# Gated linear attention with a sandwich of layer norms: the attention half of one kernel rewritten

## What was changed

Queries are no longer padded: each head's 64 rows of keys and queries go through a matmul of their own, over 64 partitions, with half the columns. Queries and keys lie side by side in one tile `Z`, so that at each level one VectorE operation multiplies the first blocks' keys and the second blocks' queries; GpSimd does none of these. The diagonal is a level of block size 0, merged under a mask like the others, and the token-major projections of queries and keys are gone; the squared key norms come from small matmuls of squared keys by a selector of heads. One merge serves both pairs of a half. States are 64 wide instead of 128. The layer norms are applied by ScalarE in place of VectorE. The second half's values, states and outputs (phase "p") are done beside the first levels of the next group.

```diff
-            Q0 = sbuf(att, "Q0", [P, 2, 2, GT])
-            Q = sbuf(att, "Q", [P, NP_, 2, GT])
-            K = sbuf(att, "K", [P, NP_, GT])
...
+            Z = sbuf(att, "Z", [P, NP_, 2, ZW])
+            Q0 = sbuf(att, "Q0", [P, 2, GT])
+            KSQ = sbuf(att, "KSQ", [P, 2, GT])
...
+            def apply(row, src, dst):
+                for t in range(NT):
+                    last = nc.scalar.activation(dst(t), src(t), ACT.Identity, scale=RSA[:, row, t:t + 1], bias=NBA[:, row, t:t + 1])
+                return last
...
+            def run_products(p, sz):
+                src = AL[:, p, :] if sz == 1 else TT[:, p, T_AT[sz]:T_AT[sz] + GT // sz]
+                return src.rearrange("p (m two) -> p two m", two=2)
+            def run_of_tile(p, t):
+                return TT[:, p, T_AT[P] + t:T_AT[P] + t + 1]
+            def halves(p, sz):
+                both = Z[:, p, :, :].rearrange("p x w -> p (x w)")[:, sz:sz + 2 * (ZW - sz)].rearrange("p (x w) -> p x w", x=2)[:, :, 0:GT]
+                return both.rearrange("p x (m two s) -> p x m two s", two=2, s=sz)[:, :, :, 0, :]
+            def queries(p, h, cols):
+                return Z[h * DH:(h + 1) * DH, p, 0, cols]
+            def keys(p, h, cols):
+                return Z[h * DH:(h + 1) * DH, p, 1, cols]
...
+            BESIDE = {(0, 0): [("r", "p0"), ("r", "p1"), ("w", "p0")],
+                      (0, 1): [("w", "p1"), ("kv", "p")],
+                      (0, 2): [("k", 2), ("q", 2), ("a", 2)],
+                      (0, 3): [("f", "p"), ("k", 3)],
+                      (0, 4): [("s", 1), ("q", 3), ("a", 3)],
+                      (0, 5): [("o", 0), ("v", 0)],
+                      (0, 6): [("o", 1), ("v", 1)],
+                      (0, 7): [("t", 0), ("v", 2), ("v", 3)],
+                      (1, 0): [("r", "a0"), ("r", "a1"), ("w", "a0")],
+                      (1, 1): [("w", "a1"), ("kv", "a")],
+                      (1, 2): [("k", 4), ("a", 4)],
+                      (1, 3): [("f", "a"), ("a", 5)],
+                      (1, 4): [("q", 4), ("k", 5)],
+                      (1, 5): [("q", 5), ("s", 2)],
+                      (1, 6): [("x", 0)],
+                      (1, 7): [("l", 0)]}
+            TAILING = [("r", "b0"), ("r", "b1"), ("w", "b0"), ("w", "b1"), ("kv", "b"), ("f", "b")]
+            STEPS = [(c, l) for c in range(2) for l in range(NL)]
...
+                            elif kind == "s":
+                                pe.wait_ge(s.act_evac, evac("k", 2 * n + 1))
+                                for j in range(2):
+                                    for t in range(NT):
+                                        last = nc.tensor.matmul(bank[:, t * 4 + 2 * j:t * 4 + 2 * j + 2], KSQ[:, j, t * P:(t + 1) * P], SELH[:, :],
+                                                                start=True, stop=True)
+                            elif kind == "kv":
+                                c = half_of(n)
+                                pe.wait_ge(s.act_evac, evac("r", n + "1"))
+                                for j in range(2):
+                                    for t in range(kv_tiles(n)):
+                                        for h in range(2):
+                                            head = (2 * c + j) * 2 + h
+                                            last = nc.tensor.matmul(bank[h * DH:(h + 1) * DH, (j * NT + t) * DH:(j * NT + t + 1) * DH],
+                                                                    KTOK[:, j, t, h * DH:(h + 1) * DH], V[:, t, head * DH:(head + 1) * DH],
+                                                                    start=True, stop=True)
+                                last.then_inc(s.kv_done, 1)
+                                return
...
                         def level(c, l, i):
-                            p, sz = 2 * c + i, LEVELS[l]
-                            if l == 1:
+                            p, sz, bank = 2 * c + i, LEVELS[l], L[l % 2]
+                            if l == 0:
                                 if c:
-                                    pe.wait_ge(s.s_step, NT * (i + 1))
+                                    pe.wait_ge(s.act_evac, max(evac("k", p), evac("q", p)))
+                            elif l == 1:
+                                if c:
                                     pe.wait_ge(s.q_one, i + 1)
                             else:
-                                if l == 2:
-                                    pe.wait_ge(s.q_two, 2 * c + i + 1)
-                                else:
-                                    pe.wait_ge(s.q_upv if i else s.q_up, uq(c, l - 1))
-                                pe.wait_ge(s.k_up, up(c, l - 1, i))
-                                if 2 < l < BLOCKS + 2:
-                                    pe.wait_ge(s.merged, mg(c, l - 2, i))
-                                elif l >= BLOCKS + 2:
-                                    pe.wait_ge(s.placed, pl(c, l - 2, i))
+                                pe.wait_ge(s.up, up(c, l - 1, i))
+                            if c and l < 2:
+                                pe.wait_ge(s.placed, pl(0, l + BLOCKS))
+                            elif l >= 2:
+                                pe.wait_ge(s.merged, mg(c, l - 2))
                             for t in range(NT):
-                                k = K[:, p, t * P:(t + 1) * P]
-                                q = Q[:, p, :, t * P:(t + 1) * P]
-                                at = BANK[l] * GT
-                                if l < BLOCKS:
-                                    for b in range(0, P, CB):
-                                        last = nc.tensor.matmul(L[i][b:b + CB, at + t * CB:at + (t + 1) * CB], k[:, b:b + CB],
-                                                                q[:, :, b:b + CB].rearrange("p h (m two s) -> p h m two s", two=2, s=sz)[:, :, :, 1, :],
-                                                                start=True, stop=True)
-                                    continue
-                                for b in range(0, P, 2 * sz):
-                                    last = nc.tensor.matmul(L[i][b:b + sz, at + 2 * t * sz:at + 2 * (t + 1) * sz], k[:, b:b + sz],
-                                                            q[:, :, b + sz:b + 2 * sz], start=True, stop=True)
+                                for b in range(0, P, CB if l < BLOCKS else 2 * sz):
+                                    for h in range(2):
+                                        if l == 0:
+                                            cols = slice(t * P + b, t * P + b + CB)
+                                            out = bank[b:b + CB, h, (i * NT + t) * CB:(i * NT + t + 1) * CB]
+                                            last = nc.tensor.matmul(out, keys(p, h, cols), Q0[h * DH:(h + 1) * DH, i, cols], start=True, stop=True)
+                                        elif l < BLOCKS:
+                                            cols, n = slice(t * P + b, t * P + b + CB), CB // 2
+                                            out = bank[b:b + CB, h, (i * NT + t) * n:(i * NT + t + 1) * n]
+                                            seconds = queries(p, h, cols).rearrange("p (m two s) -> p m two s", two=2, s=sz)[:, :, 1, :]
+                                            last = nc.tensor.matmul(out, keys(p, h, cols), seconds, start=True, stop=True)
+                                        else:
+                                            n, of = P // 2 // sz, b // (2 * sz)
+                                            out = bank[b:b + sz, h, (i * NT + t) * sz:(i * NT + t + 1) * sz]
+                                            last = nc.tensor.matmul(out, keys(p, h, slice(t * P + b, t * P + b + sz)),
+                                                                    queries(p, h, slice(t * P + b + sz, t * P + b + 2 * sz)), start=True, stop=True)
                             last.then_inc(s.lv_done, 1)
...
+                        for c, l in STEPS:
+                            for i in range(2):
+                                level(c, l, i)
+                            for it in plan[c, l]:
+                                beside(it)
+                        if final:
+                            for it in TAILING:
+                                beside(it)
...
-                        def last_update(c, i):
-                            p = 2 * c + i
-                            act.wait_ge(s.lv_done, lv(c, NL - 1, i))
-                            for t in range(NT):
-                                q = Q[:, p, :, t * P + DH:(t + 1) * P]
-                                last = nc.scalar.activation(q, q, ACT.Copy, scale=run_products(p, DH)[:, t, 0:1])
-                            last.then_inc(s.q_last, 1)
...
-                        def own_keys(tiles):
-                            for t in tiles:
-                                v.wait_ge(s.act_evac, evac("n", t))
```

(149 more changed lines are left out.)

612 lines of the change are left out of this document (249 added, 363 removed).

## What the kernel has to compute

```python
def _L0_attn_ref(x, Wq, Wk, Wv, Wa, ba, Wo, gamma, beta):
    xn = (x - mu) / jnp.sqrt(var + LN_EPS) * gamma + beta
    q = heads(xn @ Wq)                 # 8 heads of 64
    k = heads(xn @ Wk)
    v = heads(xn @ Wv)
    alpha = jax.nn.sigmoid(heads(xn @ Wa + ba))
    k = k / jnp.maximum(knorm, NORM_EPS)
    def step(S, inp):
        q_t, k_t, v_t, a_t = inp
        S = a_t[..., None] * S + k_t[..., None] * v_t[..., None, :]
        o_t = jnp.einsum('bhji,bhj->bhi', S, q_t)
        return (S, o_t)
    _, outs = lax.scan(step, S0, (q, k, v, alpha))
    out = jnp.moveaxis(outs, 0, 1).reshape(Bx, Tx, D_INNER) @ Wo
    return out + residual
x = x + _layernorm(_L0_attn_ref(_layernorm(x), ...))
x = x + _layernorm(_L0_ffn_ref(_layernorm(x), ...))
```

## Baseline

| what | value |
|---|---|
| median of three runs | 1834.37 us (1829.94 to 1838.12) |
| profiled execution, own time | 1832.86 us |
| profiled execution, span of its records | 1830.7 us |
| PE (TensorE matmul) busy | 1505.6 us (82%) |
| DVE (VectorE) busy | 1374.0 us (75%) |
| POOL (GpSimd) busy | 1053.5 us (58%) |
| ACT (ScalarE) busy | 948.8 us (52%) |
| granted TensorE clock, mean | 0.92 |

### Profiler output for the unedited kernel

One profiled execution on the slowest core, in us unless ns is written; L12 is line 12 of the kernel. 1 busy time (PEld: TensorE's weight loads), 2 busy tenths in 40 slices (PEclk: granted clock), 3 DMA queues, 4 the chain that ended last, 5 costly groups with the idle time before them and its releaser, 6 DMA issues. The chain is left out here.

```text
span 1830.7 us, 47434 instructions
## 1 busy us (share of the span) xinstructions
PE 1505.6 (82%) x18608; PEld 1137.3 (62%) x18608; DVE 1374.0 (75%) x3266; ACT 948.8 (52%) x1944; POOL 1053.5 (58%) x954
## 2 busy tenths in 40 slices
PE   3787877877878787788777778777799999999997
PEld 2565656655656565665556656556567777777775
DVE  3988978778797897878779698787866566655664
ACT  3455444554545545354454445544356666566664
POOL 3656545554465554555556456454457667666675
PEclk9889988988988989898899899897899999999999
DMA  6000000000000000000000000000000000000000
GB/s 183 3 2 2 2 2 2 2 1 2 2 2 2 2 2 2 2 2 2 2 2 2 2 2 1 2 3 1 1 6 7 12 6 11 6 6 11 6 7 18
DMA packets 17549, 15.23 MB, mean 8 GB/s; under 512 B 2672, under 2 KB 14816, under 8 KB 17376
## 3 DMA queue, kind: packets, MB, share of 16 engines
q1 hardware_dynamic: 17376, 12.59, 2.4%
HBM read 8.39 MB, written 4.19 MB: 7 GB/s over the span
## 5 line engine op out<-in xcount | busy, mean ns | idle before, releaser
L1319 POOL TENSOR_TENSOR HGL<-HG,HGH 128x512 fp32r<-128x512 f32 x224 | 289.8, 1298 | 175.3 <-ACT HGH L1264 171.6
L1016 POOL TENSOR_TENSOR Q<-Q,TT 128x512 f32<-128x512 f32 x160 | 212.8, 1330 | 240.3 <-PE L L566 180.8
L914 DVE TENSOR_TENSOR K<-K,TT 128x256 f32<-128x256 f32 x384 | 274.7, 720 | 60.9 <-PE L L566 36.7
L566 PE MATMUL L<-Q,K 128*32 128x32 f32 x10240 | 150.2, 209 | 107.6 <-DVE Q L1016 47.0
L566 PEld LDWEIGHTS L<-Q,K 128*32 128x32 f32 x10240 | 122.1, 121 | 186.5 <-issue 64.9
L1355 DVE TENSOR_TENSOR TU<-SG,U 128x512 f32<-128x512 f32 x176 | 119.8, 681 | 146.4 <-PE U L284 80.4
L816 POOL TENSOR_TENSOR RN<-N,HALF 128x8 f32<-128x8 f32 x64 | 109.0, 1721 | 172.4 <-POOLq L503 172.4
L1271 ACT ACTIVATE SG<-G 128x512 f32<-128x512 f32 x224 | 133.1, 594 | 116.3 <-PE G L284 116.3
L571 PE MATMUL L<-Q,K 128*32 128x64 f32 (+1 forms) x1536 | 124.9, 257 | 66.6 <-DVE Q L1016 47.9
L1020 POOL TENSOR_TENSOR Q<-Q,AL 128x1024 f32<-128x1024 f32 x63 | 164.6, 2623 | 21.5 <-ACT AL L685 21.5
L1264 ACT ACTIVATE HGH<-HG 128x512 fp32r<-128x512 f32 x224 | 140.8, 629 | 60.8 <-DVE HG L1359 56.5
(11 more groups left out here) (184 smaller groups left out, 3903.3 us busy)
## 6 DMA issues: line engine op xcount, KB each, us to landing
out<-X SPq DMA_DIRECT2D x16, 256.0 KB, 2.3
GUR<-in_L_ffn_w_gate SPq DMA_DIRECT2D x1, 704.0 KB, 18.1
GUR<-in_L_ffn_w_up SPq DMA_DIRECT2D x1, 704.0 KB, 6.0
WD<-in_L_ffn_w_down SPq DMA_DIRECT2D x1, 704.0 KB, 5.4
X<-in_L_attn_x SPq DMA_DIRECT2D x1, 256.0 KB, 2.8
Q<-in_L_attn_Wq SPq DMA_DIRECT2D x1, 256.0 KB, 3.0
Q<-in_L_attn_Wk SPq DMA_DIRECT2D x1, 256.0 KB, 3.7
Q<-in_L_attn_Wv SPq DMA_DIRECT2D x1, 256.0 KB, 4.0
```

What stands on the lines that cost most here:

```text
L566: last = nc.tensor.matmul(L[i][b:b + CB, at + t * CB:at + (t + 1) * CB], k[:, b:b + CB], q[:, :, b:b + CB].rearrange("p h (m two s) -> p h ...
L914: nc.vector.tensor_tensor(k, k, t, ALU.mult).then_inc(s.k_up, 1)
L1016: return engine.tensor_tensor(q, q, t, ALU.mult)
L1319: nc.gpsimd.tensor_tensor(HGL[0:rows, n % RING, :], HG[0:rows, n % RING, :], HGH[0:rows, n % RING, :].bitcast(F32), ALU.subtract).then_inc ...
```

## Forecast, written ahead of the run

TensorE was to set the pace in place of the VectorE-TensorE chain: about 67 us a group, 10 less, over 15 to 16 groups some 150 us gone, a little given back; 1685 us predicted, range 1590 to 1780.

## Timing with the edit

The kernel now needs 2.9% more time.

| | before | after |
|---|---|---|
| median | 1834.25 us | 1887.72 us (1880.55 to 1890.6) |
| ratio after to before | | 1.0286, 95% interval 1.025 to 1.0323 |
| span of the profiled execution | 1830.7 us | 1885.9 us |

A forecast was written before the change was run, and what follows sets the result against it.

The forecast's parts named there:

- VectorE was to fall from 66 us a group to about 43: Level updates, token-major passes and layer norms: VectorE, busy 66.1 us a group, falls to about 43 and stops setting the pace.
- TensorE was to be busy for about 63 us a group: TensorE per group: at most 9.7 us of projections and about 2 us more go, level matmuls add 13; about 63 busy.
- The diagonal and the doubling of the levels up to block size 16: TensorE's level matmuls: 640 records a group become 1,536 with the diagonal, 13 us more at an unchanged 14.8 ns each.
- TensorE's idle time was to be 6 to 8 us a group: TensorE's waits per group: other work after each pair of levels covers the updates, so 15.7 us idle becomes 6 to 8.
- The likeliest group: One group of tokens in the attention half: about 67 us, 10 less than before.
- The last group was to give back a little: End of the last group: its second half now ends uncovered, giving back a little of some 150 us gained.
- The strongest way named to the other side: Doubled small matmuls cost 25 ns a record, TensorE busy 78 us a group, kernel about 1,900 us; slower had chance 0.10.

## Afterwards

### Why the prediction was wrong

The main cause: the change splits each small level matmul over 128 rows into one for each head over 64 rows, and with the diagonal as a level more this makes 864 level matmuls (1,728 records) a group out of 368. They fall on TensorE, which the same change makes the engine that sets the pace. With the padded queries and one matmul for both heads put back, which also lengthens VectorE's updates, and all the rest of the rewriting kept, the kernel took 1824.3 us in place of 1887.7, 0.9907 of the time before (0.9875 to 0.9939) where the whole change gives 1.0286. With the split taken away and nothing added for it (one matmul that sums both heads) it took 1691.4 us: the second set of matmuls costs 196 us, 10.2 of a group's 11.65 us as TensorE's busy time. Without it the rewriting, though with its heads not told apart, is 142 us faster than the kernel before.

- VectorE was to fall from 66 us a group to about 43 and to stop setting the pace. Right, and it fell further: 62.8 us became 35.8 over the same 900 us of both traces, and TensorE's waits for updates are all but gone (78.5 us became 1.3 in these 900 us).
- TensorE was to be busy for about 63 us a group. Right in the sum, 62.9 us (61.2 before), though not in its terms. The diagonal and the doubling of the levels up to block size 16 were to add 13 us and added 8.1 (9.3 to 17.4 us), because a record of the narrow form took 11.1 ns (162.0 us for 14,592) and not the 14.8 of the wide one. The levels of block size 32 and 64, which the sum left out, fell by 2.6 us (7.5 to 4.9). The small matmuls for the key norms, which the sum took for nothing, took 4.4 us a group.
- TensorE's idle time was to be 6 to 8 us a group, "with other work after each pair of levels covering the updates". This step failed. The work covers the updates, but idle time stayed: 16.2 us against 15.8. Waits for updates were only 6.7 of the 15.8 us before (78.5 us in 900), so covering all of them would by itself have left 9. And in their place came waits for code: gaps that end 1.2 to 1.75 us after 16 KB of instructions have landed grew from 2.9 to 11.1 us a group. The traces bear out this reading: twice the records need nearly twice the code (16.9 loads a group, 9.0 before) and need it in bursts, since a level uses up 256 records in 1.3 us, while loads started at least 3.25 us apart; with half the level matmuls it was 10.4 loads and 5.3 us. Another 3.3 us are projections that wait for a PSUM bank until the states are stepped; stepping them one level earlier made the kernel 30 us faster.
- The likeliest group was to take 67 us, though 63 busy and 6 to 8 idle add up to 69 to 71; no term accounts for the difference. 79.15 were measured: some 9 of the 12 between lie in idle time (16.2 for 6 to 8), the other 3 were lost in that sum. That the kernel with one matmul for both heads has a group of 67.5 us and comes within 7 us of the forecast time is luck: its group is 52.7 busy and 14.8 idle, not 63 and 6 to 8. The last group was to give back a little; it gave back 24 us, from the last input's conversion to the experts (136.1 for 111.8 us).
- The strongest way named to the other side had the right cause with the wrong price: the doubled matmuls were to cost 25 ns a record and keep TensorE busy for 78 us a group. They got cheaper one by one (11.1 ns) and TensorE was busy for 62.9; their number did the harm. That its 1,900 us lies near the 1887.7 is luck: 78 busy with 6 to 8 idle make groups of 84 to 86 us, which over 15 to 16 groups is some 1,940 to 1,980 us for the kernel.

What is shown and what is not: that the split into one matmul for each head decides between faster and slower is shown by the two kernels without it, at 1824.3 and 1691.4 us. The order of the states' steps cost 30 us beside it. The granted clock fell from 0.89 to 0.82 with the change; it was 0.82 with one matmul for both heads as well, so the 196 us are not the clock's, but what it adds to the time against the kernel before is not shown. The jump back of the loop is no part of it: written out, the kernel before gains 42 us and the changed one 41. With straight code on both sides, the trade stands clear: waits other than for code fall from 13.0 to 5.9 us a group, waits for code rise from 0.6 to 7.5, idle time is 13.6 and 13.4. That these gaps are waits for code is read from their times, and what they would give back by themselves stays open. With one matmul for both heads they fell by 5.8 us and other waits took up 4.4 of it; a run that spread the levels' matmuls between longer ones cut them by 3.1 us but delayed VectorE's work and took 1950.0 us.

The Trainium skill, in "Runtime: NRT & Kernel Launch", section "Instruction fetch mechanics", says that code comes in blocks of 256 instructions, loaded ahead in order, at a cost that is "mostly hidden", and that a taken branch breaks the loading ahead. The traces agree on the block (16 KB a load) and on the branch (41 and 42 us for writing the loop out); they do not agree that it is hidden where records are as short as these. The Trainium skill also says, in "TensorEngine Tiling (Array Packing)", section "Instruction Overhead", that one should not take a tiling factor from a dimension that is already small; the rows agree: half the columns and half the rows brought a record from 14.6 ns (108.7 us for 7,424) to 11.1, not to a half or a quarter.

### What to carry to other kernels

Before you trade padding for more instructions, ask which engine will set the pace afterwards, and count records on that one: a record of a small matmul had a nearly fixed price here (14.6 ns at 128 rows by 32 columns, 11.1 at 64 by 16), so halving its shape and doubling its number lost. Idle time marked "issue" in the middle of a run of matmuls that wait for nothing is worth laying beside the instruction queue's loads. The loop here, whose body is far larger than one load, paid at each jump back; writing its 7 iterations out gave 2% in either form.

### What the runs showed of the hardware

- Price of a record of the level matmuls, by rows x columns: 128 x 32 14.6 ns before the change and 13.0 with the padding put back, 128 x 16 12.6 ns (106.6 us for 8,448), 64 x 16 11.1 ns. Records of different tiles overlap; this is busy time over count.
- After a load of 16 KB landed, a TensorE that stood still went on some 1.4 us later (1.34 and 1.40 us at 606.1 and 610.3 us). A jump back cost TensorE two gaps, 5.2 and 2.5 us at 590 us.
- The mean granted clock of the stretch from 150 to 1050 us fell from 0.89 to 0.82 with the change, and came back only to 0.85 with the padding. At 611.1 us, at a granted clock of 1.00, a projection's matmul took 0.39 us (the 2.4 GHz level). TensorE had stood for 2.14 us until 610.3, and stood again for 1.97 us until 613.5; from 614.1 on such matmuls took 0.63 us, at 0.50 (the 1.2 GHz level). What the lower clock cost by itself was not isolated.
